# Next phase's projections and key strips in the expert banks, first scores at the head of the slot

**Profiler page.** The page is one execution under the profiler, slowest core; times in us unless marked ns, Lnnn a source line. Parts: engine busy times, 40 slices in busy tenths (PEclk is TensorE's granted clock), DMA queues, the critical chain, the costliest instruction groups (busy, mean ns, idle before and its releaser), DMA issues.

```text
span 835.2 us, 17893 instructions
## 1 busy us (share of the span) xinstructions
PE 763.1 (91%) x6320; PEld 617.9 (74%) x6320; DVE 524.4 (63%) x2340; ACT 397.6 (48%) x738; POOL 101.0 (12%) x164
## 2 busy tenths in 40 slices
PE   3677999999999999999999989889898899999997
PEld 2343687887888787787888866666676688887987
DVE  5657666656676765655556567887787866655232
ACT  1252535444444667677666733424242354544543
POOL 4758101011000000000010100000010101000000
PEclk9986999999999999999999995999798999999999
DMA  6636000100000240000000001100000000000000
GB/s 170 202 108 179 27 1 1 52 1 2 2 1 27 64 115 1 2 1 2 1 2 1 2 2 39 38 1 2 1 1 1 1 2 1 8 2 8 1 8 7
DMA packets 22151, 22.72 MB, mean 27 GB/s; under 512 B 3104, under 2 KB 15920, under 8 KB 22064
## 3 DMA queue, kind: packets, MB, share of 16 engines
q1 hardware_dynamic: 22064, 21.57, 9.2%
HBM read 21.04 MB, written 0.52 MB: 26 GB/s over the span
## 4 chain that ended last, share of the span: by engine, by line
PE 80%; DVE 10%; issue 4%; DMA 2%; ACT 2%; SPq 2%; POOL 1%; ACTq 0%; DVEq 0%
PE ybank L531 25%; PE hbank L531 22%; PE smax L531 12%; PE sexp L531 12%; PE cbank L531 8%; DVE smax L1061 2%; DVE qm_stack L1081 2%; PE cbank L659 1%; DMA up_in<-in_up_w 1%; DVE acc L1214 1%; SPq L363 1%; DVE q_lo L1002 1%; DMA pre_act<-in_mask 1%; POOL mask L405 1%; DVE row_max L1061 1%
## 5 line engine op out<-in xcount | busy, mean ns | idle before, releaser
L877 ACT ACTIVATE probs<-sexp 128x1024 f32<-128x1024 f32 x96 | 98.3, 1024 | 135.7 <-PE sexp L531 135.5
L915 ACT ACTIVATE hidden<-hbank,hid_bias 128x256 f32<-128x256 f32 x256 | 100.3, 475 | 77.1 <-PE hbank L531 76.9
L531 PE MATMUL ybank<-down_a,hidden 128*128 128x128 f32 x1024 | 129.4, 279 | 1.6 <-DVE acc L1214 1.6
L531 PEld LDWEIGHTS ybank<-down_a,hidden 128*128 128x128 f32 x1024 | 119.2, 192 | 8.1 <-issue 2.3
L1061 DVE CUSTOM_DVE_ANT_0 smax<-smax,mask 128x256 f32<-128x256 f32 x224 | 88.3, 456 | 57.3 <-PE smax L531 49.9
L531 PE MATMUL hbank<-normed_hi,up_hi 128*128 128x256 f32 x384 | 116.5, 303 | 1.4 <-ACT hidden L915 1.3
L531 PE MATMUL hbank<-normed_lo,up_hi 128*128 128x256 f32 x384 | 107.9, 281 | 0.0
L531 PE MATMUL hbank<-normed_hi,up_lo 128*128 128x256 f32 x384 | 107.8, 281 | 0.0
L1214 DVE SCALAR_TENSOR_TENSOR acc<-ybank,gate_use,acc 128x128 f32<-128x128 f32 x224 | 68.0, 345 | 50.6 <-PE ybank L531 50.2
L531 PE MATMUL smax<-k_stack,q_stack 32*128 32x256 f32 x480 | 63.7, 340 | 21.0 <-DVE qm_stack L1081 17.7
L531 PEld LDWEIGHTS hbank<-normed_hi,up_hi 128*128 128x128 f32 x384 | 72.6, 189 | 9.7 <-issue 7.0
(11 more groups left out here) (198 smaller groups left out, 1266.4 us busy)
## 6 DMA issues: line engine op xcount, KB each, us to landing
up_in<-in_up_w SPq DMA_DIRECT2D x24, 256.0 KB, 2.6
pre_act<-in_mask SPq DMA_DIRECT2D x16, 256.0 KB, 2.8
glu_w<-in_glu_w SPq DMA_DIRECT2D x3, 512.0 KB, 5.1
x<-in_x SPq DMA_DIRECT2D x4, 128.0 KB, 2.6
ctx_t<-in_ctx_t SPq DMA_DIRECT2D x4, 128.0 KB, 2.6
out<-x SPq DMA_DIRECT2D x4, 128.0 KB, 1.8
wk<-in_wk SPq DMA_DIRECT2D x1, 256.0 KB, 3.0
wv<-in_wv SPq DMA_DIRECT2D x1, 256.0 KB, 3.4
```

The costliest lines, as they stand in the source:

```text
L531: return nc.tensor.matmul(o, lhs, rhs, **kw)
L877: last = act.activation(probs[:, k % PROBS, :, :, :].rearrange("p j t n -> p (j t n)"), sexp[:, :, :].rearrange("p j n -> p (j n)"), ACT.Exp)
L915: last = act.activation(hidden[:, done % 2, 2 * u + c, :], hbank[:, u, c * S:(c + 1) * S], func, bias=hid_bias[layer][:, e, 2 * u + c:2 * ...
```

**Timings so far.**

| | before |
|---|---|
| median of 3 runs | 836.03 us (833.27 to 836.88) |
| profiled execution, its own time | 837.02 us |
| its span | 835.2 us |
| TensorE busy | 763.1 us (91%) |
| VectorE busy | 524.4 us (63%) |
| ScalarE busy | 397.6 us (48%) |
| one exponential of a step, 128x1024 (x96), mean | 1,024 ns |
| in the chain of waits at 239 us: transposes of the feed-forward rows | 0.22 us |
| in the chain of waits at 239.30 us: scores of the last step into `sexp` | 0.86 us |
| granted TensorE clock, 98 to 500 us / 500 to 550 / 550 to 600 / 600 to 650 | 1.00 / 0.82 / 0.88 / 0.93 |

**Computes.**

```python
x = x + tanh(g_xattn[l]) * xattn_l(layernorm(x), ctx, ctx, ...)   # softmax(q k^T / sqrt(8) + mask or band or decay) v, 16 heads
x = x + tanh(g_ffn[l])  * ffn_l(layernorm(x), ...)                # router softmax, top 2 (layer 3: top 1), gated experts
# l = 0..3; hidden: relu (0, 3), gelu (1), silu(x w1) * (x w3) (2)
```

**Patch.** The projections of phase `nxt`, its turned rows and its key strips are written to `hbank`; its query strips alone are written to `smax`. Key and query strips both come at the end of step 8. TensorE's and ScalarE's last exp scores and exponentials of the slot (step 9) come ahead of the turned feed-forward rows, and the copy of the query strips ahead of both. The first maximum scores of a slot come ahead of its first expert. `kv_project` waits until the slot's experts have left `hbank`, and what follows in `hbank` waits for `k_ready`. On VectorE, layer 2's first hidden units come behind the first maxima.

```diff
 kv_project(n):
-                    if n:
-                        pe.wait_ge(qm_ready, GROUPS * n)
-                    mm(smax[:, 1, 0:S], wk[:, layer, :], ctx_t[b][:, :], ...)
+                    if n > LAG:
+                        pe.wait_ge(hid_ready, 2 * experts_before(n - LAG))
+                    elif n:
+                        pe.wait_ge(max_red, STEPS * n)
+                    mm(hbank[:, 0, 0:S], wk[:, layer, :], ctx_t[b][:, :], ...)
...
 q_project(n):
-                    mm(smax[:, 0, S:2 * S], wq[:, n // LANES, :], an.normed_t[:, :], ...)
+                    mm(hbank[:, 1, S:2 * S], wq[:, n // LANES, :], an.normed_t[:, :], ...)
...
 spread_k(n), spread_q(n):
-                    spread(n, "k", smax, k_lo, k_spread)
+                    spread(n, "k", hbank, k_lo, k_spread)
...
-                    pe.wait_ge(k_ready, n + 1)
+                    if n:
+                        pe.wait_ge(qm_ready, GROUPS * n)
                     spread(n, "q", smax, q_lo, q_spread)
...
 turn_gates(n):
+                    if n + LAG + 1 < PHASES:
+                        pe.wait_ge(k_ready, n + LAG + 2)
...
 TensorE, each slot:
+                    if a is not None and f is not None:
+                        max_scores(a, 0)
                     if f is not None:
                         for e in range(ahead):
                             up(f, e)
...
-                        elif a is not None and s < STEPS:
+                        elif a is not None and 0 < s < STEPS:
                             max_scores(a, s)
                         if nxt is not None and s == STEPS:
                             kv_project(nxt)
-                            turn(an, nxt, smax[:, 0, :])
-                        if nxt is not None and s == STEPS + 1:
-                            spread_k(nxt)
+                            turn(an, nxt, hbank[:, 1, :])
...
+                        last_exp = a is not None and s == STEPS + 1 and not early
+                        if last_exp:
+                            exp_scores(a, s - 2)
                         if prev is not None and s == STEPS + 1:
                             if f is not None:
                                 pe.wait_ge(hid_ready, 2 * experts_before(prev))
+                            if nxt is not None:
+                                pe.wait_ge(k_ready, nxt + 1)
                             turn(fn, prev, hbank[:, 1, :])
...
-                        if a is not None and 2 <= s < STEPS + 2 and not early:
+                        if a is not None and 2 <= s < STEPS + 2 and not early and not last_exp:
                             exp_scores(a, s - 2)
...
                         if prev is not None and s == STEPS + 1:
                             logits(prev)
-                        if nxt is not None and s == STEPS + 1:
+                        if nxt is not None and s == STEPS:
+                            spread_k(nxt)
                             spread_q(nxt)
...
 ScalarE, each step:
+                        if nxt is not None and s == STEPS + 1:
+                            copy_q_stack(nxt)
...
+                        if a is not None and s == STEPS + 1:
+                            exponentials(a, s - 2)
                         if prev is not None and s == STEPS + 1:
                             copy_turned_high(prev)
                             copy_turned(fn, prev, hbank[:, 1, :])
...
-                        if a is not None and 2 <= s and not glu and not gelu_first:
+                        if a is not None and 2 <= s < STEPS + 1 and not glu and not gelu_first:
                             exponentials(a, s - 2)
...
-                        if nxt is not None and s == STEPS + 1:
-                            copy_q_stack(nxt)
...
 VectorE, each slot:
-                    if fl == 2:
-                        glu_hidden(f, 0)
...
                             reduce_max(a, s)
                             if s % 2:
                                 split_max(a, s // 2)
+                        if fl == 2 and s == 0:
+                            glu_hidden(f, 0)
```

More of the change, by code:

```diff
@@ L537, in kv_project @@
                     pe.wait_ge(ctx_loaded[b], 16)
-                    if n:
-                        pe.wait_ge(qm_ready, GROUPS * n)
-                    mm(smax[:, 1, 0:S], wk[:, layer, :], ctx_t[b][:, :], start=True, stop=True).then_inc(k_proj, 1)
+                    if n > LAG:
+                        pe.wait_ge(hid_ready, 2 * experts_before(n - LAG))
+                    elif n:
+                        pe.wait_ge(max_red, STEPS * n)
+                    mm(hbank[:, 0, 0:S], wk[:, layer, :], ctx_t[b][:, :], start=True, stop=True).then_inc(k_proj, 1)
                     for t in range(TT):
-                        last = mm(smax[:, 1, S + t * D:S + (t + 1) * D], ctx_t[b][:, t * P:(t + 1) * P], wv[:, layer, :],
+                        last = mm(hbank[:, 0, S + t * D:S + (t + 1) * D], ctx_t[b][:, t * P:(t + 1) * P], wv[:, layer, :],
                                   start=True, stop=True)
@@ L555, in q_project @@
                     pe.wait_ge(q_scaled, 1 if n < LANES else 4)
-                    mm(smax[:, 0, S:2 * S], wq[:, n // LANES, :], an.normed_t[:, :], start=True, stop=True)\
+                    mm(hbank[:, 1, S:2 * S], wq[:, n // LANES, :], an.normed_t[:, :], start=True, stop=True)\
                         .then_inc(q_proj, 1)
@@ L760, in _ @@
                 kv_project(0)
-                turn(an, 0, smax[:, 0, :])
+                turn(an, 0, hbank[:, 1, :])
                 q_project(0)
@@ L927, in _ @@
                 act.wait_ge(w_first, FIRST)
-                high_part(0, "k", k_proj, k_hi, smax[:, 1, 0:S])
-                copy_turned(an, 0, smax[:, 0, :])
+                high_part(0, "k", k_proj, k_hi, hbank[:, 0, 0:S])
+                copy_turned(an, 0, hbank[:, 1, :])
                 act.wait_ge(q_scaled, 2)
-                high_part(0, "q", q_proj, q_hi, smax[:, 0, S:2 * S])
+                high_part(0, "q", q_proj, q_hi, hbank[:, 1, S:2 * S])
                 copy_q_stack(0)
@@ L940, in _ @@
                         if nxt is not None and s == STEPS:
-                            copy_turned(an, nxt, smax[:, 0, :])
-                            high_part(nxt, "k", k_proj, k_hi, smax[:, 1, 0:S])
-                            high_part(nxt, "q", q_proj, q_hi, smax[:, 0, S:2 * S])
+                            copy_turned(an, nxt, hbank[:, 1, :])
+                            high_part(nxt, "k", k_proj, k_hi, hbank[:, 0, 0:S])
+                            high_part(nxt, "q", q_proj, q_hi, hbank[:, 1, S:2 * S])
+                        if nxt is not None and s == STEPS + 1:
+                            copy_q_stack(nxt)
                         if prev is not None and s == 1:
@@ L1011, in take_v @@
                     for t in range(TT):
-                        src = smax[:, 1, S + t * D:S + (t + 1) * D].rearrange("p (h d) -> p h d", d=DK)
+                        src = hbank[:, 0, S + t * D:S + (t + 1) * D].rearrange("p (h d) -> p h d", d=DK)
                         dst = v_cols[:, n % 2, t, :, 1:1 + DK]
@@ L1025, in copy_k_stack @@
                         dve.wait_ge(decay_made, 1)
-                        dve.tensor_tensor(k_stack[:, n % 2, :, :], smax[:, :, :].rearrange("p a (c n) -> p (a c) n", n=S),
+                        dve.tensor_tensor(k_stack[:, n % 2, :, :], hbank[:, :, :].rearrange("p a (c n) -> p (a c) n", n=S),
                                           key_rows[:, :].unsqueeze(1).broadcast_to([P, GROUPS, S]), ALU.add)\
@@ L1030, in copy_k_stack @@
                     dve.tensor_scalar(k_stack[:, n % 2, :, :].rearrange("p g n -> p (g n)"),
-                                      smax[:, :, :].rearrange("p a n -> p (a n)"), ones_rows[:, 0:1], None,
+                                      hbank[:, :, :].rearrange("p a n -> p (a n)"), ones_rows[:, 0:1], None,
                                       ALU.add).then_inc(k_ready, 1)
@@ L1255, in _ @@
                 dve.wait_ge(spread_made, 6 * GROUPS + 1)
-                low_part(0, "k", k_hi, k_lo, smax[:, 1, 0:S])
+                low_part(0, "k", k_hi, k_lo, hbank[:, 0, 0:S])
                 take_v(0)
-                low_part(0, "q", q_hi, q_lo, smax[:, 0, S:2 * S])
+                low_part(0, "q", q_hi, q_lo, hbank[:, 1, S:2 * S])
                 copy_k_stack(0)
@@ L1284, in _ @@
                         if nxt is not None and s == STEPS:
-                            low_part(nxt, "k", k_hi, k_lo, smax[:, 1, 0:S])
+                            low_part(nxt, "k", k_hi, k_lo, hbank[:, 0, 0:S])
                             take_v(nxt)
@@ L1295, in _ @@
                         if nxt is not None and s == STEPS:
-                            low_part(nxt, "q", q_hi, q_lo, smax[:, 0, S:2 * S])
+                            low_part(nxt, "q", q_hi, q_lo, hbank[:, 1, S:2 * S])
                         if fl is not None and a is not None and s < STEPS and s % 2 and (fl, s) != (2, 1):
```

**Outcome.** Change in run time: +5.0%.

The changed kernel takes 876.94 us (median of 4 runs, 873.45 to 877.3) where the kernel before took 834.65 us beside it: ratio 1.0496, 95% interval 1.0455 to 1.0536. It is 42 us slower, outside the predicted range of 848 to 872 us, on the forecast side.

What follows compares the result with a forecast made beforehand. The prediction took TensorE, busy 91% of the span, to set the pace, so that added waits lengthen the kernel. Its sum was 836 + 24 + 5 - 3 = 862 us; it predicted 861 us, 848 to 872 in 8 cases of 10.

Steps and rivals of the forecast that it cites:

- its own sum: Whole kernel: 836 us before, plus 24 and 5 us of waits, less 3 us of gains, gives 862 us.
- the two places where TensorE would wait: Router logits in step 9, 24 us over slots 1 to 15; projections in layer 2's four slots, 5 us.
- 26 us of added idle time: TensorE's forecast terms together: 24 us before the logits, 5 us before layer 2's projections, less 3 us of gains.
- 1.9 us of idle a slot: Step 9, between transposes and logits: ScalarE's queue takes 3.0 us, TensorE has 0.86 and 0.22 of work; 24 us in all.
- Layer 2's projections: Four slots with layer 2's experts: projections need both expert banks free, so start 1.2 us later each, 5 us.
- The gains: Projections no longer wait for the last maxima, and first scores lead the slot: 3 us saved for both.
- the way to a faster kernel that the prediction named: Earlier maxima shorten layer 2's chains, all 21.8 us of waits go, logits stay on time: 815 to 830 us.

**Why it came out slower, and by more than forecast.**

The forecast was 861 us, 848 to 872 (its own sum gives 862); the measured time is 876.94 us, against 834.65 before. It was right that the change is slower, and right about the two places where TensorE would wait. It had 26 us of added idle time and took TensorE's busy time as unchanged; the trace has 20.6 us of idle and 19.7 us of longer matmuls. That second term was missing.

**Main cause: the order of step 9.** A slot is ten steps, about 50 us, and step 9 is its last. The change puts TensorE's last exp scores ahead of the transposes of the feed-forward rows, and ScalarE's copy of the query stack and last exponentials ahead of the copies that follow those transposes. ScalarE works in order, so the router logits wait until it gets there, and TensorE has nothing between transposes and logits. Shown from both ends: with the last scores and exponentials moved ahead in the kernel before, old banks and all, it took 866.95 us against 833.64 beside it, 33 us; with the whole order taken out of the changed kernel it took 855.63 us in place of 876.94 (ratio 1.0228 in place of 1.0496), 21 us less. So the order is half to four fifths of the 42 us; the parts don't simply add up. The page "PSUM — Partial Sum Buffer" of the Trainium skill, section "Engine vs sequencer instructions", says that ScalarE's queue is strictly first in, first out, and that matmuls too start in program order; the trace agrees, with the exponentials at 249.25, the copies at 250.15 and 250.42 and the logits at 250.87.

**The step that failed: the gap was priced by its length alone.** The prediction estimated 1.9 us of idle a slot and 24 us in all. The trace has 1.3 us at most in a slot and 16.8 us over 16 slots: too high by 7 us. From the end of the query strips (248.29) to the logits ScalarE's queue took 2.6 us and not 3.0, and TensorE had 1.25 us of work in that time and not 1.08. But behind the gap TensorE ran at 1.2 GHz for a stretch in many slots, and that was not in the sum. In the 4 us behind each of the 16 gaps the mean clock was 0.50 to 0.69 ten times (once it was down before the gap) and 1.00 six times; behind the same logits in the kernel before it was down once. An up matmul took 0.41 us instead of 0.28 there, and the same 6,320 matmuls took 782.8 us in place of 763.1: 19.7 us of the 40.3 us by which the span grew. One whole slot shows both: between the projections at 241.60 and 293.07 us it took 51.47 us, where the same slot took 48.44 before; 1.3 us of the difference is idle and 1.7 is busy time. At 1.7 us each, the nine gaps behind which the clock newly fell come to an estimated 15 of the 19.7 us.

That the gap is what brought the half clock is shown by filling it: 6 to 11 unused matmuls between transposes and logits in thirteen slots left the logits where they were (in one slot 1.78 us behind the transposes, 1.77 without the fillers) and the time fell to 864.78 us. The clock behind the logits was 1.00 in all thirteen; in the two slots of the same run with a gap of over 1 us left unfilled (1.33 and 1.08 us) it was 0.57 on the mean of the next 4 us. The page "TensorE: Matmul & The Clock Gate" of the Trainium skill, section "What's actually happening", says that the throttled state is the default and that activity releases it, with 1.2 and 2.4 GHz as the two levels; the trace agrees with the two levels: 0.50 of full speed from 150 to 153 us and 1.00 from 103 to 146 us. Not every gap was followed by half clock: a gap of 1.12 us at 356 us was not, one of 1.11 us at 408 us was. Which gap is followed by one stays open.

**Layer 2's projections.** The prediction gave 1.2 us for each of four slots, 5 us, because the projections now wait for both expert banks. The wait is 1.9 to 2.3 us in each, 8.1 us in all, where the same projections had waited 2.9 us before for the last maxima. The net idle time was forecast right (5.2 us against 5). In the changed kernel the matmuls of these four slots took 3.1 us longer than before, at a granted clock of 0.89 against 0.90. With the order of step 9 undone these four slots were still 13.3 us longer than before, at a clock of 0.84, and 9.9 us of that were longer matmuls. The first scores' lead alone, put into the kernel before, lengthened them by 2.5 us at 0.89, so most of the 13.3 us seems to come with the new banks and their waits; that the projections' wait is what lowers the clock here is not shown. Making the last hidden units earlier gave 871.39 us, ratio 1.0402 against 1.0496, with spread enough that its worth isn't settled; part of the wait moved to the exp scores.

**The gains.** The prediction gave 3 us for the waits on the maxima and the first scores' lead, on the argument that the second scores keep their place behind two lots of expert matmuls. TensorE's waits for `qm_stack` (the query strips with the maxima folded in) went from 29.4 to 28.8 us over both readers: the first kind of scores and the projections lost 3.8 us, the exp scores gained 3.2. And 2.9 us of what the projections lost are already in the net 5.2 us above, so as far as the 3 us counted them as a gain, they were counted twice. The lead alone, in the kernel before, took 844.95 us against 837.75: no gain, and a loss, of which 2.8 us are scores that came before their strips were copied. The gain was over-sized by some 3 us, and the way to a faster kernel that the prediction named, all these waits gone, did not come about.

What stays open: why 22 us are left with the order undone (855.63 against 833.64). In its profiled run most of it lies in the slots with layer 2's experts, whose clock seems to differ from run to run: four runs took 846.85 to 858.14 us, with mean clocks between 0.934 and 0.960. A kernel with the old banks for layer 2 alone wasn't tried.

**What to carry to other kernels.**

Before an item is moved ahead in one engine's queue, list what the other engines wait for behind it: here 1 us of exponentials put ahead of two small copies made the busiest engine wait for them once a slot. On a TensorE that is otherwise full, price a new gap by its length and again by the half clock that may follow; here longer matmuls cost 19.7 us and all added idle time 20.6 us. And when an experiment undoes an order, look through the whole queue for the next item that it pushes back: putting the rows ahead but leaving the gates behind moved the gap by two instructions and hid the answer.

**What was not expected of the hardware.**

A gap of 1.3 us in a slot of 51 us, in which TensorE was otherwise busy for all but 0.8 us, was followed by a stretch at 1.2 GHz: the clock was 1.00 up to 251.4 us, 0.60 on the mean of the next 3.8 us, and 0.97 behind it. TensorE was not idle at all in that stretch. The extra work of 110 unused matmuls in such gaps made the kernel 12 us faster than without them, while the two gaps of over 1 us that were left open were each followed by a clock of 0.57 over 4 us.
